# A transformer block on 8 cores: the first weights loaded as plain float32 and cast by VectorE, V's second weights loaded early into a place of their own

**Trace summary.** The page is one execution under the profiler, slowest core; times in us unless marked ns, Lnnn a source line. Parts: engine busy times, 40 slices in busy tenths (PEclk is TensorE's granted clock), DMA queues, the critical chain, the costliest instruction groups (busy, mean ns, idle before and its releaser), DMA issues.

```text
span 993.7 us, 19232 instructions; the slowest of 8 cores (987.6 to 993.7 us)
## 1 busy us (share of the span) xinstructions
PE 931.0 (94%) x6088; PEld 389.0 (39%) x6088; DVE 523.3 (53%) x934; ACT 548.8 (55%) x706; POOL 312.2 (31%) x465
## 2 busy tenths in 40 slices
PE   2998999999999999988998999999999899999996
PEld 1442333333333333323444444444444344444442
DVE  2633343434353444356467578888888960433222
ACT  2765787878789899968654444444444340111010
POOL 2451212121222212116454344444445470211111
PEclk9999999999999999989999999999999999999999
DMA  8714121112254221124653522222222059332321
GB/s 228 224 29 79 27 44 35 35 36 55 70 128 119 39 53 36 57 77 97 204 146 86 128 43 44 43 43 44 42 43 44 1 76 200 106 127 102 111 85 64
DMA packets 40449, 80.72 MB, mean 81 GB/s; under 512 B 17056, under 2 KB 17184, under 8 KB 40096
## 3 DMA queue, kind: packets, MB, share of 16 engines
q0 software_dynamic: 11728, 35.66, 19.6%
q1 hardware_dynamic: 28192, 43.66, 13.3%
q10 hardware_dynamic: 432, 0.17, 0.1%
HBM read 89.56 MB, written 17.17 MB: 107 GB/s over the span
## 4 chain that ended last, share of the span: by engine, by line
PE 80%; DMA 6%; ACT 5%; issue 4%; DVE 2%; POOL 2%; SPq 0%; ACTq 0%; DVEq 0%; POOLq 0%
PE ps L885 22%; PE ps L903 17%; PE ps L651 11%; PE ps L742 7%; PE ps L761 6%; PE ps L639 5%; PE ps L817 4%; ACT s_p L1007 4%; PE ps L857 2%; PE ps L865 2%; PE ps L774 2%; DMA s_x<-x 2%; DMA inv<-s_small 1%; DMA s_wv<-wv 1%; DMA s_wqk<-wqk 1%
## 5 line engine op out<-in xcount | busy, mean ns | idle before, releaser
L1007 ACT ACTIVATE s_p<-ps,s_small 128x1024 bf16<-128x1024 f32 (+1 forms) x320 | 298.3, 984 | 62.4 <-PE ps L742 60.2
L903 PE MATMUL ps<-s_wd,s_h 128*128 128x512 bf16 x768 | 165.9, 379 | 0.0
L651 PE MATMUL ps<-s_xt,s_wqk 128*128 128x512 bf16 x512 | 129.1, 381 | 1.3 <-DMA s_wqk<-wqk 1.3
L742 PE MATMUL ps<-s_q,s_k 64*128 64x512 bf16 (+3 forms) x640 | 103.3, 353 | 12.5 <-ACT s_p L1007 11.7
L903 PEld LDWEIGHTS ps<-s_wd,s_h 128*128 128x128 bf16 x768 | 75.1, 98 | 90.6
L1071 ACT ACTIVATE s_xy<-s_xy,s_small 128x1024 f32<-128x1024 f32 x16 | 18.4, 1148 | 148.9 <-POOL s_small L1336 148.9
L1479 POOL TENSOR_TENSOR s_m<-s_m,s_m 128x512 f32<-128x512 f32 x40 | 56.2, 1406 | 125.6 <-ACT s_m L1056 125.6
L761 PE MATMUL ps<-s_p,s_v 128*32 128x512 bf16 (+3 forms) x1280 | 89.7, 355 | 0.5
L1331 POOL TENSOR_SCALAR s_small<-s_small 128x1 f32<-128x1 f32 x48 | 23.8, 496 | 190.8 <-DVE s_small L1086 188.2
L885 PE MATMUL ps<-s_xt,s_wr 128*128 128x512 bf16 x320 | 82.1, 379 | 0.0
L1349 POOL TENSOR_TENSOR s_q<-s_q 128x512 bf16<-128x512 bf16 x32 | 35.6, 1114 | 146.5 <-DVE s_q L1174 145.7
(11 more groups left out here) (117 smaller groups left out, 1288.0 us busy)
## 6 DMA issues: line engine op xcount, KB each, us to landing
s_wr<-wgu POOLq DMA_DIRECT2D x20, 512.0 KB, 5.2
s_r<-inv SPq DMA_DIRECT2D x64, 128.0 KB, 2.9
s_xy<-x SPq DMA_DIRECT2D x16, 512.0 KB, 4.5
y<-s_xy SPq DMA_DIRECT2D x16, 512.0 KB, 2.9
s_x<-x SPq DMA_DIRECT2D x12, 512.0 KB, 16.3
s_wd<-wd POOLq DMA_DIRECT2D x24, 256.0 KB, 10.5
s_wqk<-wqk POOLq DMA_DIRECT2D x8, 512.0 KB, 5.9
s_xb<-x POOLq DMA_DIRECT2D x8, 512.0 KB, 5.1
```

The source lines that it names most:

```text
L651: m = pe.matmul(bank(b), wqk_at(c, w)[:, 128 * kc:128 * (kc + 1)], xt(si, kc, 0, 512), start=(kc == 0), stop=(kc == ND - 1))
L742: m = pe.matmul(bank(2 * (u % 2) + i)[:, 0:w], k_at(c)[64 * i:64 * i + 64, 128 * kt:128 * (kt + 1)], q_at(c)[64 * i:64 * i + 64, 512 * b + ...
L903: m = pe.matmul(bank(2 * (j % 4) + h), h_at(hc, 128 * j, 128), s_wdt[hc][:, 512 * h:512 * (h + 1)], start=(hc == 0), stop=(hc == NHC - 1), ...
L1007: act.activation(dst, src, AF.Exp, bias=nB[:, c:c + 1], scale=QSCALE).then_inc(m_ex, 1)
```

**Timings so far.**

| | before |
|---|---|
| time, median of 3 | 998.12 us (997.77 to 998.39) |
| profiled execution, span of the slowest core | 993.7 us |
| TensorE busy | 931.0 us, 94% of the span |
| VectorE / ScalarE / GpSimd busy | 523.3 / 548.8 / 312.2 us |
| first statistics / first transposes | 7.20 / 13.47 us |
| table load of ScalarE | 10.79 us, 1.28 us long |
| first score product of pair 0 | 76.16 us |
| granted TensorE clock, mean of the core | 0.989 |

**Task.**

```python
# X: (8, 2048, 1024) float32; weights 1024 x 1024; FFN hidden size 3072, int32 weights
def attn(X):                                   # 16 heads of 64
    q, k, v = (heads(X @ W + b) for W, b in ((Wq, bq), (Wk, bk), (Wv, bv)))
    scores = where(causal, q @ k.T / sqrt(64), -inf)
    return merge(softmax(scores) @ v) @ Wo + bo
def ffn(x):                                    # weights are integers / 127
    return (silu(x @ wg.T) * (x @ wu.T)) @ wd.T
x = x + layernorm(attn(layernorm(x)))
x = x + layernorm(ffn(layernorm(x)))
```

**Modification.** The first half of V's weights (2 MB) and the first pair's Q and K weights (1 MB) are loaded by SyncE as plain float32, V's in two halves behind the third x tile, Q and K's behind the fourth; VectorE casts them to bf16 in six pieces, between its statistics. TensorE waits for the pieces, and makes the V products of tiles 0 and 1 in two halves each. The second half of V's weights is loaded by GpSimd's casting queue at tile 9, into a place that is free until pair 5. ScalarE gets a small operation ahead of the first normalisation, which brings its table load forward.

```diff
--- before.py
+++ after.py
@@ -111,11 +111,13 @@
 
     yield ("t", 0)
     yield ("t", 1)
-    yield ("v", 0)
+    yield ("va", 0)
+    yield ("va", 1)
     yield ("t", 2)
-    yield ("v", 1)
+    yield ("vb", 0)
+    yield ("vb", 1)
+    yield ("v", 2)
     yield ("t", 3)
-    yield ("v", 2)
     yield ("v", 3)
     yield ("qk", "q", 0)
     yield ("qk", "k", 0)
@@ -373,6 +375,9 @@
     s_small = sbuf("s_small", 624, F32, "small")
 
     s_x0 = sbuf("s_x0", 6144, F32, "p")
+    s_wvf = sbuf("s_wvf", 4096, F32, "q", 4096)
+    s_wqf = sbuf("s_wqf", 2048, F32, "q2")
+    s_wv2 = sbuf("s_wv2", 4096, BF16, "q", 24576)
     s_h = sbuf("s_h", 49152, BF16, "v")
     s_gp = [sbuf("s_gp0", 2048, BF16, "k"), sbuf("s_gp1", 2048, BF16, "k", 4096),
             sbuf("s_gp2", 2048, BF16, "bv"), sbuf("s_gp3", 2048, BF16, "wqk", 4096)]
@@ -437,12 +442,14 @@
     m_bo = sem("bo_in")
     m_xp = [sem("x_first_in%d" % i) for i in range(10)]
     m_da = sem("den_sum")
-    m_xl = [sem("x_in%d" % i) for i in range(4)]
     m_x2 = [sem("x_again%d" % i) for i in range(NJ)]
     m_xs = [sem("x1_stored%d" % i) for i in range(NJ)]
     m_xr = [sem("x1_again%d" % i) for i in range(4)]
     m_yo = [sem("y_stored%d" % i) for i in range(4)]
     m_wv = sem("wv_in")
+    m_wvf = [sem("wv_plain_in%d" % i) for i in range(2)]
+    m_wqf = sem("wqk_plain_in")
+    m_wc = sem("weights_cast")
     m_wqk = [sem("wqk_in%d" % i) for i in range(3)]
     m_wo = [sem("wo_in%d" % i) for i in range(3)]
     m_gu = [sem("gu_in%d" % i) for i in range(4)]
@@ -634,10 +641,14 @@
         def v_piece(half, j, i, b):
             if i == 0:
                 claim(b)
-                pe.wait_ge(m_wv, 16 * (half + 1))
+                if half == 1:
+                    pe.wait_ge(m_wv, 16)
+            if half == 0:
+                pe.wait_ge(m_wc, i + 1)
+            wv = (s_wv, s_wv2)[half]
             for kc in (2 * i, 2 * i + 1):
                 m = pe.matmul(bank(b), xt(j // 4, kc, 128 * (j % 4), 128),
-                              s_wv[:, 512 * kc:512 * (kc + 1)], start=(kc == 0), stop=(kc == ND - 1))
+                              wv[:, 512 * kc:512 * (kc + 1)], start=(kc == 0), stop=(kc == ND - 1))
             if i == 3:
                 m.then_inc(m_vp, 1)
                 n["v"] += 1
@@ -646,7 +657,10 @@
         def qk_piece(w, c, si, i, b):
             if i == 0:
                 claim(b)
-                pe.wait_ge(m_wqk[c % 3], 16 * (c // 3 + 1))
+                if c == 0:
+                    pe.wait_ge(m_wc, 5 if w == "q" else 6)
+                else:
+                    pe.wait_ge(m_wqk[c % 3], 16 * (c // 3 + (c % 3 != 0)))
             for kc in (2 * i, 2 * i + 1):
                 m = pe.matmul(bank(b), wqk_at(c, w)[:, 128 * kc:128 * (kc + 1)], xt(si, kc, 0, 512),
                               start=(kc == 0), stop=(kc == ND - 1))
@@ -707,9 +721,9 @@
                 pe.wait_ge(m_xn, ev[1] + 1)
                 transposes(xn_at(ev[1]), b, m_xt)
                 bank_free[b] = (m_xc, ev[1] + 1)
-            elif ev[0] == "v":
+            elif ev[0] in ("v", "va", "vb"):
                 pe.wait_ge(m_xc, ev[1] + 1)
-                for i in range(4):
+                for i in {"v": range(4), "va": range(2), "vb": range(2, 4)}[ev[0]]:
                     v_piece(0, ev[1], i, ev[1] % 4)
             else:
                 if ev[0] == "qk":
@@ -959,6 +973,8 @@
             act.activation(xn_at(t), x0_at(t), AF.Identity, bias=lncell(t, 2),
                            scale=lncell(t, 1)).then_inc(m_xn, 1)
 
+        act.wait_ge(m_ones, 2)
+        act.activation(s_junk[:, 0:1], zero[:, 0:1], AF.Identity, bias=0.0, scale=1.0)
         xn_out(0)
         xn_out(1)
         q0 = 0
@@ -1138,6 +1154,17 @@
             if t >= 4:
                 v.wait_ge(m_rs, t - 3)
             stats(x0_at(t), t)
+            if t == 2:
+                for i in range(4):
+                    if i % 2 == 0:
+                        v.wait_ge(m_wvf[i // 2], 16)
+                    v.tensor_copy(s_wv[:, 1024 * i:1024 * (i + 1)],
+                                  s_wvf[:, 1024 * i:1024 * (i + 1)]).then_inc(m_wc, 1)
+            if t == 3:
+                v.wait_ge(m_wqf, 16)
+                for i in range(2):
+                    v.tensor_copy(s_wqk[:, 1024 * i:1024 * (i + 1)],
+                                  s_wqf[:, 1024 * i:1024 * (i + 1)]).then_inc(m_wc, 1)
             if t >= 4:
                 if t == 4:
                     v.wait_ge(m_bv, 16)
@@ -1343,6 +1370,8 @@
                 g.wait_ge(m_q0, n["qk"])
             else:
                 g.wait_ge(m_qe, n["qk"] - 8)
+            if i == 0 and first:
+                g.wait_ge(m_wc, 6)
             if i >= 2 and first:
                 g.wait_ge(m_np, i - 1)
             src = (q_at if w == "q" else k_at)(c)[:, 512 * si:512 * (si + 1)]
@@ -1368,7 +1397,6 @@
             g.dma_start(s_wdt[n["wd"]][:], dWd[n["wd"]]).then_inc(m_wd[WD_GROUP[n["wd"]]], 16)
             n["wd"] += 1
 
-        g.dma_start(s_wv[:], dWv[0]).then_inc(m_wv, 16)
         g.wait_ge(m_ones, 1)
         for j in range(NJ):
             g.wait_ge(m_var, j + 1)
@@ -1376,8 +1404,9 @@
                 g.wait_ge(m_xn, j - 3)
             step(g.tensor_copy(mx1[:, j:j + 1], mean_at(j)))
             rsigma(j, lncell(j, 1), var_at(j), mean_at(j), EPS, lncell(j, 2), m_rs)
-            if j == 2:
-                wqk_load(0)
+            if j == 9:
+                g.wait_ge(m_wc, 4)
+                g.dma_start(s_wv2[:], dWv[1]).then_inc(m_wv, 16)
             if j == 12:
                 wqk_load(1)
             if j in (9, 13):
@@ -1389,8 +1418,6 @@
         square("q", 0, 3, False)
         square("k", 0, 3, False)
         wqk_load(2)
-        g.wait_ge(m_vp, NJ)
-        g.dma_start(s_wv[:], dWv[1]).then_inc(m_wv, 16)
         wqk_load(3)
 
         for ev in full_walk():
@@ -1511,7 +1538,13 @@
             if j >= 10:
                 sp.wait_ge(m_xn, j - 9)
             sp.dma_start(x0_at(j), dX[128 * j:128 * (j + 1), :]).then_inc(m_xp[j % 10], 16)
+            if j == 2:
+                for i in range(2):
+                    sp.dma_start(s_wvf[:, 2048 * i:2048 * (i + 1)],
+                                 dWv[0, :, 2048 * i:2048 * (i + 1)]).then_inc(m_wvf[i], 16)
             if j == 3:
+                sp.dma_start(s_wqf[:], dWqk[0]).then_inc(m_wqf, 16)
+            if j == 4:
                 sp.dma_start(s_bv[:], dBv).then_inc(m_bv, 16)
         sp.dma_start(s_bo[:], dBo).then_inc(m_bo, 16)
```

**After the run.** About level: a run takes 0.21% less time than it did.

| | before | after |
|---|---|---|
| time, median of 21 runs each | 997.77 us | 995.60 us |
| ratio after / before | | 0.9979 (95% interval 0.9971 to 0.9987) |
| span of the slowest core, profiled execution | 993.7 us | 994.8 us |
| mean of the 8 cores: statistics of tile 3 / tile 4 start | 19.64 / 22.56 us | 20.16 / 24.97 us |
| mean: first Q, K product | 31.97 us | 34.40 us |

Faster by 2.1 us, not by 11. Tiles are counted from 0, so tile 3 is the fourth and tile 4 the fifth. The means are over the starts that the timelines of the eight cores show. The profiled spans don't show the gain: they are single executions, and 995.60 is the median of 21.

A forecast was written before the change was run, and what follows sets the result against it. The prediction took the opening, up to 37 us, to be bound by arrivals, with TensorE pausing nowhere behind it. 998.1 - 7.6 (opening) - 4 (V's second weights) = 986.5 us, called 987 for possible give-back; range 983 to 992 us.

The forecast's parts named there:

- the opening: Start of the kernel, up to 37 us: said to be bound by arrivals and to end at 29 instead of 36.6 us, 7.6 us gained.
- The fourth x tile is there at 15 to 16.5 us: Opening loads: about 4.2 MB, or 12 us, issued from 1 us with some 2 us of latency, bring this tile then.
- 361 GB/s from the start: Opening loads: plain x and weights were to share this rate, seen at 18 to 24 us, once casting transfers were gone.
- from the fourth tile's statistics to V of that tile: Opening: 5.0 us from statistics to transposes, copy 1.0, then V about 1.9 and Q and K 3.6, ending at 29 us.
- The two casts of Q, K hide in that chain: VectorE in the opening: these casts cost no time beside the fourth tile's path from statistics through transposes, copy and V.
- My bound: VectorE in the opening: each of six weight casts takes at most 1.29 us, the time of its 1024-column statistics.
- The strongest way to the other side: Opening: V's 2 MB and casts ahead of the fourth tile lose the gain; 999 us if x tiles also late; slower 0.03.
- Two terms of the sums: Opening: transposes at 22, copy, V, Q and K give 29 us; pair 0: six matmuls take 1.35 instead of 2.38 us.
- the second gain: Pair 0: no 2.97 us wait for V's second weights, and six matmuls in 1.35 instead of 2.38 us; about 4 us.
- What the opening gains moves everything after it: After the opening: TensorE has no pause, 17.00 of 17.00 us busy from 45 to 62, so the gain carries through.

**Why the prediction was wrong.**

The change was forecast to gain 7.6 us in the opening and 4 us in the first pair of heads, 11 us in all (987 us, range 983 to 992). It gained 2.1 us: 995.60 us, ratio 0.9979 (0.9971 to 0.9987). **The main cause: the opening got longer instead of shorter, because the first Q and K products were held by a chain that the forecast hadn't followed: through ScalarE's order to the fifth x tile, which the change had put behind the Q and K weights.** Tiles are counted from 0, so the fourth is tile 3 and the fifth tile 4. The first V product of tile 4, from which on the kernel runs unchanged (37.5 us to the first score), starts at 40.09 us on the mean of the eight cores where it was 37.63. With the early load of V's second weights alone, without the plain weights, the kernel took 992.41 us (ratio 0.9948, 0.9930 to 0.9967): the opening's part of the change costs about 3 us of the 5 that the other part brings.

- **"The fourth x tile is there at 15 to 16.5 us", its statistics at 17: the first step that failed.** They start at 20.16 us on the mean; before it was 19.64. I took 361 GB/s from the start, from a window at 18 to 24 us. On core 7 the changed kernel moved 182 GB/s in the first 10 us and 311 in the next 10. And what had moved by 20 us was 4.9 MB (1.82 + 3.11), more than the 4.2 MB up to that tile, so transfers issued behind it, the Q and K weights first, were already taking a part. A plain transfer is also larger in this profile: the kernel's DMA traffic went from 80.72 to 82.31 MB with the same 89.56 MB read from HBM. The difference, 1.59 MB, is half of the 3.1 MB now loaded plain, so a casting transfer counts at its bf16 size.
- **The step that mattered more: from the fourth tile's statistics to V of that tile, 6 us were forecast (5.0 and a copy of 1.0) and 11.6 measured on the mean (20.16 to 31.76).** I had Q and K start once tile 3 was normalised, transposed, copied and multiplied. But ScalarE issues the copy of tile 2 behind the normalisation of tile 3, and that of tile 3 behind the normalisation of tile 4. So Q and K, which need tiles 0 to 3, also wait for the fifth tile. With tile 3 loaded ahead of V's weights, its statistics at 12.87 us, nothing was won (995.11 us, Q and K at 33.49). With the two copies issued ahead of those normalisations as well, and the same arrivals, Q and K started at 28.42 and the kernel took 991.56 us. Even then the opening was 2.9 us shorter than before (V of tile 4 at 34.73), not 7.6.
- **"The two casts of Q, K hide in that chain": they don't.** VectorE issues the fifth tile's statistics behind these casts, and the casts wait for the 1 MB of Q and K weights, which the change had also put ahead of the fifth tile in the queue. The fifth tile's statistics went from 22.56 to 24.97 us on the mean. On cores 1, 3, 5 and 7 they started 0.03 to 0.25 us after the casts with no wait for the tile; on the other four the tile came last, by 0.30 to 0.70 us. With both the load and the casts moved behind the fifth tile the kernel took 992.94 us, and V of tile 4 came 1.7 us sooner. What the queue and what VectorE's order cost of this, each alone, stays open.
- **The new order of TensorE was overlooked as a cost.** The change put V of tile 2 ahead of tile 3's transposes. As V of tile 2 can't start before tile 3 is normalised anyway, transposes and copy then stood bare between the two V's; on core 7 this, and not the fifth tile, was what the copy of tile 3 waited for last (2.03 us). With the old order V of tile 4 came 1.6 us sooner (994.76 us, ratio 0.9971, whose interval covers 0.9979), of which 0.5 us came from an earlier fifth tile. This and the late fifth tile overlap; their shares were taken one by one, not together.
- **The clock, left out of the sum.** TensorE idles 5.23 us ahead of V of tile 2 on core 7; the granted clock is then 0.50 (1.2 GHz) from 28 to 38 us, where it was 1.00 before, and two V's of 3.57 us stand where two had taken 3.62 together. It follows from the wait, and added 3.5 us to it on that core (7.14 against 3.62). The Trainium skill, "TensorE: Matmul & The Clock Gate", section "What's actually happening", says that "the default state is throttled, and activity releases the throttle"; the trace agrees, with 0.50 after that pause and 1.00 from 38 us on.
- **The casts were priced too high, but the time that VectorE lost to them was the waiting.** My bound was 1.29 us each; two take 1.29, so 0.65 each, and VectorE waited for data between them. The Trainium skill, "VectorE: DVE Perf Modes", section "Mode 2×_2P — use both read ports for one tensor", states that a float32 copy within SBUF can run at twice the plain rate; the trace agrees, with 1024 columns in 0.65 us against 1.29 us for the statistics of as many.
- **The strongest way to the other side** was that V's 2 MB ahead of the fourth tile, and the casts ahead of its statistics, eat the opening's gain. The gain was lost, and in part in this kind of place, but one tile later: at the Q and K weights and their casts, ahead of the fifth tile. With the fourth tile loaded ahead of V's 2 MB the time stayed the same (995.11 us); what V's 2 MB cost by themselves that doesn't say, as the fifth tile held Q and K there.
- **Two terms of the sums.** Transposes at 22, copy 1.0, V 1.9 and Q and K 3.6 make 28.5 us, not 29; the transposes themselves (0.61 us at the upper clock) weren't named. And six V matmuls at the upper clock take 1.47 us, not 1.35, as a row of 1.47 in the changed kernel shows, so the second gain adds up to 3.9 us. Neither changes the outcome.
- **The second weights: right in kind, and 4 us lies within what was measured.** Alone they brought 5.2 us (3.3 to 7.0). On the mean of the cores the stretch from the first score product to VectorE's copy of the second group went from 20.95 to 17.84 us, but not evenly. Cores 0, 2, 5 and 7 had waited 2.6 to 3.5 us for these weights, and their granted clock was 0.50 to 0.58 from 88 to 90 us; they won 4.4 to 6.1 us (23.97 to 17.84 on core 2). The other four had waited 0.7 to 1.2 us, stayed at 1.00, and won 0.9 to 1.4. The time is that of the slowest core.
- **"What the opening gains moves everything after it": right, and it held for a loss.** In every kernel here the stretch from V of tile 4 to the first score is 37.5 us.

**What to carry to other kernels.**

When a load is moved forward, follow the consumer's chain through the instruction order of every engine on it: an in-order engine that issues "copy of tile j" behind "normalise tile j+1" makes j wait for the arrival of j+1, and everything put ahead of that tile, in the DMA queue or in the order of the engine that reads it first, is paid for. Here, with weights and tiles in one DMA stream at a share of 0.98 to 1.00, loading the fourth tile sooner won nothing by itself; the gains came from not hanging early work on the late fifth tile, and from having that tile sooner. Price an opening by the bytes per microsecond of that very stretch, and look at the cores with the longest wait, not only at the mean.

**What the runs showed of the hardware.**

- Nearly the same busy share of the DMA engines stands for different rates: on core 7 of the changed kernel the 10 us from 10 to 20, at a share of 1.00, moved 311 GB/s, and 28 to 38 us, at 0.98, 326, but 4 to 6 us, at 1.08, only 180. In the first 10 us, 182 GB/s on the whole, nothing moved in the first 2.
- GpSimd ran slower during VectorE's casts: on core 7, while the two casts of Q and K ran (24.70 to 25.99), its multiplication took 0.85 instead of 0.57 us and the next step 0.52 instead of 0.26. On core 6 that next step took 1.29 us, from 13.95, beside V's first two casts (13.89 to 15.18). Core 7:

```profile
...
24.58 0.85 POOL L1359 TENSOR_TENSOR s_small<-s_small 128x1 f32<-128x1 f32 x1
25.61 0.52 POOL L1360 TENSOR_SCALAR s_small<-s_small 128x1 f32<-128x1 f32 x1 [0.17 <-POOL s_small L1359]
...
28.75 0.57 POOL L1359 TENSOR_TENSOR s_small<-s_small 128x1 f32<-128x1 f32 x1
29.50 0.26 POOL L1360 TENSOR_SCALAR s_small<-s_small 128x1 f32<-128x1 f32 x1 [0.18 <-POOL s_small L1359]
...
```

- The first V products of an execution ran at half speed (eight in 3.57 us on core 7 before, 3.39 after) while the profile shows a granted clock of 1.00 there; the granted clock told of the later drop, at 28 us, but not of this one.
- What stays open: why transfers of one queue land several microseconds behind what their place in the sum of bytes would give (tile 3 ends at 4.2 MB, which core 7 had moved at about 18 us, and its statistics start at 22.13). No run took the queues apart. Open too is what a variant would bring that moves only the casts of Q and K behind the fifth tile's statistics.
